# Gated cross-attention with expert layer on one core: every engine's steps in a new straight-line order, queries in four quarter pieces

## What was changed

Loops are unrolled into one list of calls for each engine and the calls are put in another order. The queries of a batch, until now moved out of PSUM by halves (two copies, then two subtractions under one signal), are four pieces with a signal each; TensorE makes them in four calls too, each after its own place in the list. The output projection can be called in two parts. The waits on shared banks stand at other places in TensorE's list. Sizes, banks and the arithmetic of each step stay as they were.

```diff
@@ ScalarE @@
-            def queries(b, j):
-                act.wait_ge(q_ready, 2 * b + j + 1)
+            def queries(b, p):
+
+                j, g2 = divmod(p, 2)
+                act.wait_ge(q_ready, 4 * b + 2 * j + 2)
                 if b:
-                    act.wait_ge(s_ready, SB * TB * b)
-                for g2 in range(2):
-                    rows = slice(CT * g2, CT * (g2 + 1))
-                    copy_hi(q_both[rows, 2 * j:2 * j + 2, g2, :],
-                            q_bank[j][rows, :].rearrange("p (c n) -> p c n", c=2), q_hi_done)
...
+                    act.wait_ge(s_ready, SB * (TB * b - 1) + p + 1)
+                rows = slice(CT * g2, CT * (g2 + 1))
+                copy_hi(q_both[rows, 2 * j:2 * j + 2, g2, :],
+                        q_bank[j][rows, :].rearrange("p (c n) -> p c n", c=2), q_hi_done)
@@ VectorE @@
+            def queries(b, p):
+                j, g2 = divmod(p, 2)
+                dve.wait_ge(q_hi_done, 4 * b + p + 1)
+                rows, other = slice(CT * g2, CT * (g2 + 1)), slice(CT * (1 - g2), CT * (2 - g2))
+                low(q_both[other, 2 * j:2 * j + 2, g2, :], q_bank[j][rows, :].rearrange("p (c n) -> p c n", c=2),
+                    q_both[rows, 2 * j:2 * j + 2, g2, :]).then_inc(q_lo_done, 1)
...
-            queries(0, 0)
-            for t in range(TB):
-                tile_stats(1, t)
-            batch_variance(1)
-            queries(0, 1)
...
-            for j in range(SB):
-                row_max(0, j)
-                take_off(0, j)
-                if j == 2:
-                    tokens_T(1, 0)
+            row_max(0, 0)
+            take_off(0, 0)
+            queries(0, 2)
+            queries(0, 3)
+            row_max(0, 1)
+            row_max(0, 2)
+            take_off(0, 1)
+            row_max(0, 3)
+            tokens_T(1, 0)
+            take_off(0, 2)
+            take_off(0, 3)
+            tile_stats(2, 0)
+            tokens_T(1, 1)
...
             softmax_sums(0, 0)
...
             softmax_sums(0, 1)
-            for j in range(SB):
-                row_max(1, j)
-                take_off(1, j)
-                if j == 0:
-                    tokens_T(1, 1)
-                    softmax_sums(0, 2)
-                if j == 1:
-                    softmax_sums(0, 3)
-                if j == 2:
-                    queries(1, 0)
...
+            queries(1, 0)
+            queries(1, 1)
+            softmax_sums(1, 0)
+            row_max(1, 3)
+            attention(0)
@@ TensorE @@
-            def queries(b, j):
+            def queries(b, j, i):
 
                 pe.wait_ge(xT_lo_done, TB * (b + 1))
...
             def scores(t, j):
 
                 b, h = divmod(t, TB)
+                if h == 0:
+                    pe.wait_ge(q_lo_done, 4 * b + j + 1)
+                    pe.wait_ge(q_mask_done, 4 * b + j + 1)
                 if h == 0 and j % 2 == 0:
-                    pe.wait_ge(q_lo_done, 2 * b + j // 2 + 1)
-                    pe.wait_ge(q_mask_done, 4 * b + j + 2)
...
             scores(0, 0)
-            pe.wait_ge(wv_in_s, 16)
+            scores(0, 1)
             values_of(0)
-            scores(0, 1)
-            values_of(1).then_inc(v_ready, 1)
+            scores(0, 2)
             tokens_T(1, 0)
-            scores(0, 2)
             scores(0, 3)
+            values_of(1)
+            tokens_T(1, 1)
+            scores(1, 0)
             probs_T(0, 0)
-            scores(1, 0)
-            tokens_T(1, 1)
             scores(1, 1)
             scores(1, 2)
-            pe.wait_ge(xT_lo_done, 2 * TB)
+            pe.wait_ge(xT_lo_done, 4)
             probs_T(0, 1)
-            queries(1, 0)
-            scores(1, 3)
+            queries(1, 0, 0)
             pe.wait_ge(pT_done, 2)
             probs_T(0, 2)
             probs_T(0, 3)
...
+            queries(1, 0, 1)
+            pe.wait_ge(pT_done, 4)
+            queries(1, 1, 0)
+            denominators_T(0)
+            scores(1, 3)
+            pe.wait_ge(q_hi_done, 6)
+            pe.wait_ge(q_lo_done, 6)
+            attention(0)
+            queries(1, 1, 1)
+            out_projection(0, (0, 1))
+            out_projection(0, (2, 3))
+            scores(2, 0)
```

More of the change, by code:

```diff
@@ L321, in first_keys @@
[L321 to L328, removed]
@@ L347, in values @@
+            def values(b, h):
                 if b:
                     pool.wait_ge(pv_ready, TB * b)
[L349 to L367, removed]
@@ new lines, in head_constant @@
+            def head_constant():
+                then(pool.memset(head_of_four[:], SCALE))
+                for g2 in range(2):
+                    rows = head_of_four[64 * g2:64 * (g2 + 1), :]
+                    then(pool.affine_select(out=rows, in_=rows, compare_op=ALU.is_ge, fill=0.0,
+                                            base=0, pattern=[[-DH, HG]], channel_multiplier=1))
+                    signal(pool.affine_select(out=rows, in_=rows, compare_op=ALU.is_ge, fill=0.0,
+                                              base=DH - 1, pattern=[[DH, HG]], channel_multiplier=-1), consts, 4 + g2)
@@ L373, in _ @@
                                           .to_broadcast([CT, DC, HG, CT]), 1.0, 0.0, ALU.mult, ALU.add), key_idents, g2 + 1)
-            first_keys()
-            rstd_batch(1)
[L376 to L393, removed]
+            rstd_batch(0)
@@ new lines, in _ @@
+            keys_lo(2, 1, 1)
+            keys_lo(2, 1, 2)
+            keys_lo(2, 1, 3)
+            rstd_batch(3)
+            root2(2)
+            values(2, 0)
+            values(2, 1)
+            root2(3)
+            keys_hi(3, 0)
+            keys_hi(3, 1)
+            keys_hi(3, 2)
+            keys_hi(3, 3)
+            keys_lo(3, 0, 0)
+            keys_lo(3, 0, 1)
+            keys_lo(3, 0, 2)
+            keys_lo(3, 0, 3)
+            keys_lo(3, 1, 0)
+            keys_lo(3, 1, 1)
@@ L396, in _ @@
+            keys_lo(3, 1, 2)
+            keys_lo(3, 1, 3)
+            root2(4)
+            values(3, 0)
+            values(3, 1)
+            root2(5)
+            root2(6)
+            root2(7)
         @block.scalar
@@ L505, in _ @@
             tokens_T(0, 0)
             tokens_T(0, 1)
+            split_wq(0)
+            all_keys()
+            split_wq(1)
             split_wq(2)
             split_wq(3)
[L509 to L525, removed]
@@ L629, in _ @@
[L629 to L641 removed]
+            queries(1, 3)
+            exps(1, 3)
@@ new lines, in _ @@
+            exps(2, 2)
+            probs_T(2, 0)
+            gated_T(0)
+            exps(2, 3)
+            queries(2, 0)
+            tokens2_T(1)
+            queries(2, 1)
+            queries_beside_mask(2, 0)
+            queries_beside_mask(2, 1)
+            probs_T(2, 1)
+            probs_T(2, 2)
+            probs_T(2, 3)
+            exps(3, 0)
+            exps(3, 1)
+            denominators(2)
+            exps(3, 2)
+            exps(3, 3)
+            attention(2)
+            router(1)
@@ new lines, in _ @@
+            attention_hi(2)
+            queries(2, 2)
+            gated_T(1)
+            queries_beside_mask(2, 2)
+            queries(2, 3)
+            normalise(3, 0)
+            queries_beside_mask(2, 3)
+            denominators(3)
+            tokens2_T(2)
+            probs_T(3, 0)
+            probs_T(3, 1)
+            probs_T(3, 2)
+            normalise(3, 1)
+            probs_T(3, 3)
+            attention(3)
+            exps(4, 0)
+            exps(4, 1)
+            attention_hi(3)
@@ new lines, in _ @@
+            router(2)
+            tokens_T(3, 0)
+            exps(4, 2)
+            tokens_T(3, 1)
+            probs_T(4, 0)
+            gated_T(2)
+            exps(4, 3)
+            tokens2_T(3)
+            probs_T(4, 1)
+            exps(5, 0)
+            exps(5, 1)
+            exps(5, 2)
+            exps(5, 3)
+            queries(3, 0)
+            queries_beside_mask(3, 0)
+            queries(3, 1)
+            denominators(4)
+            probs_T(4, 2)
+            probs_T(4, 3)
@@ new lines, in _ @@
+            queries_beside_mask(3, 1)
+            attention(4)
+            router(3)
+            attention_hi(4)
+            gated_T(3)
+            queries(3, 2)
+            queries_beside_mask(3, 2)
+            queries(3, 3)
+            queries_beside_mask(3, 3)
+            exps(6, 0)
+            tokens2_T(4)
+            probs_T(5, 0)
+            probs_T(5, 1)
+            probs_T(5, 2)
+            denominators(5)
+            probs_T(5, 3)
+            exps(6, 1)
+            attention(5)
@@ new lines, in _ @@
+            router(4)
+            exps(6, 2)
+            attention_hi(5)
+            probs_T(6, 0)
+            exps(6, 3)
+            gated_T(4)
+            probs_T(6, 1)
+            denominators(6)
+            probs_T(6, 2)
+            tokens2_T(5)
+            probs_T(6, 3)
+            attention(6)
+            exps(7, 0)
+            attention_hi(6)
+            exps(7, 1)
```

(286 more changed lines are left out.)

838 lines of the change are left out of this document (395 added, 443 removed).

## The program it belongs to

```
x: (4, 256, 512) f32, ctx: (4, 64, 512), mask: (256, 64) bool; 32 heads of 16, 8 key groups of 4 heads; 64 experts of rank 8
n = layernorm(x); q = n @ w_q.T; k = ctx @ w_k.T; v = ctx @ w_v.T        # k, v: 8 groups of 16
p = softmax(where(mask, q k.T / 4, min)); a = (p v) @ w_out.T
x = x + tanh(g_xattn) * a
n = layernorm(x); s = (n @ Wq_w.T) @ keys.T                               # 64 router scores
gate = softmax over the 16 largest of s, 0 elsewhere
z = (n @ A_w.T) as (64, 8) * gate[:, None]; x = x + tanh(g_ffn) * 2 * (z @ B_w.T)
```

## The kernel as it stood

| what | value |
|---|---|
| median of three runs | 189.71 us (189.16 to 190.21) |
| profiled execution | 191.18 us, span 189.5 us, mean granted TensorE clock 0.981 |
| busy TensorE matmuls / VectorE / ScalarE / GpSimd | 167.4 / 156.5 / 98.9 / 69.7 us |
| score matmuls (L1044), idle before them for VectorE's subtraction (L707) | 6.0 us |
| TensorE idle by stretch: 0 to 20, 20 to 40, 40 to 60 us | 4.2, 4.8, 3.5 us |
| 60 to 160, 160 to 175, 175 to 189.5 us | 4.9, 0.5, 4.2 us |

### Profiler output for the unedited kernel

How to read it: one execution, slowest core, us unless ns; L and a number is a source line. 1 busy time by engine, 2 the same in 40 slices (tenths; PEclk the granted TensorE clock), 3 DMA queues, 4 the chain that set the end, 5 groups by cost and what they waited for, 6 DMA issues and landing times.

```text
span 189.5 us, 3563 instructions
## 1 busy us (share of the span) xinstructions
PE 167.4 (88%) x1320; PEld 147.3 (78%) x1320; DVE 156.5 (83%) x346; ACT 98.9 (52%) x180; POOL 69.7 (37%) x126
## 2 busy tenths in 40 slices
PE   5689955879959899998699999997999989999893
PEld 5578945778839789997599789986897877778781
DVE  1369999928799999999896999988979999838951
ACT  2079867547567717845575447561753467320310
POOL 7637489988889207801301048201010100101000
PEclk9999998589999999999999999999999999999999
DMA  5997003230010001000010001000010010001002
GB/s 207 275 351 277 16 25 133 102 131 6 18 41 0 0 3 55 0 3 0 0 49 12 0 0 55 3 0 0 3 57 0 2 55 3 3 0 55 0 0 111
DMA packets 5376, 9.72 MB, mean 51 GB/s; under 512 B 992, under 2 KB 1248, under 8 KB 5232
## 3 DMA queue, kind: packets, MB, share of 16 engines
q1 hardware_dynamic: 4496, 8.07, 12.3%
q10 hardware_dynamic: 864, 1.44, 2.0%
HBM read 7.41 MB, written 2.10 MB: 50 GB/s over the span
## 4 chain that ended last, share of the span: by engine, by line
PE 47%; DVE 35%; ACT 5%; DMA 5%; issue 4%; POOL 2%; ACTq 1%; POOLq 0%; DVEq 0%
PE ps_m L231 7%; PE ps_m L232 7%; PE ps_m L233 7%; DMA wq<-in_wqT 5%; PE ps_t L1062 5%; DVE probs L707 4%; DVE q_both L656 4%; DVE smax L697 4%; PE ps_t L1002 4%; PE ps_m L1077 3%; PE ps_s L231 3%; PE ps_s L233 2%; PE ps_s L232 2%; DVE x L776 2%; DVE stats L783 2%
## 5 line engine op out<-in xcount | busy, mean ns | idle before, releaser
L445 ACT ACTIVATE probs<-probs 128x512 f32<-128x512 f32 x32 | 20.1, 633 | 26.8 <-DVE probs L707 26.7
L298 POOL TENSOR_SCALAR veps<-mv 128x1 f32<-128x1 f32 (+1 forms) x12 | 2.7, 226 | 68.9 <-DVE mv L784 56.2
L1044 PE MATMUL ps_s<-kb_hi,q_both 128*128 128x256 f32 x64 | 18.2, 312 | 6.0 <-DVE probs L707 6.0
L707 DVE TENSOR_TENSOR probs<-ps_s,smax 128x512 f32<-128x512 f32 x32 | 21.9, 686 | 0.7
L697 DVE TENSOR_REDUCE smax<-ps_s 128x8 f32<-128x512 f32 x32 | 21.6, 674 | 0.0
L717 DVE TENSOR_REDUCE den<-probs 128x8 f32<-128x512 f32 x32 | 20.5, 676 | 0.9 <-ACT wk L458 0.8
L231 PE MATMUL ps_m<-aw_hi,x2T_hi 128*128 128x288 f32 x56 | 17.3, 309 | 1.3 <-DVE x2T_lo L656 1.3
L1044 PEld LDWEIGHTS ps_s<-kb_hi,q_both 128*128 128x128 f32 x64 | 12.3, 192 | 7.7 <-DVE probs L707 7.1
L1045 PE MATMUL ps_s<-kb_lo,q_mask 128*128 128x256 f32 x64 | 16.6, 287 | 0.0
L233 PE MATMUL ps_m<-aw_hi,x2T_lo 128*128 128x288 f32 x56 | 16.6, 296 | 0.0
L1062 PE MATMUL ps_t<-ident,probs 128*128 128x128 f32 x100 | 14.9, 281 | 1.8 <-ACT probs L445 1.0
(11 more groups left out here) (177 smaller groups left out, 515.1 us busy)
## 6 DMA issues: line engine op xcount, KB each, us to landing
out_x<-x SPq DMA_DIRECT2D x8, 256.0 KB, 2.0
x<-in_x SPq DMA_DIRECT2D x3, 512.0 KB, 12.8
w_raw<-in_woT SPq DMA_DIRECT2D x1, 1024.0 KB, 12.0
w_raw<-in_aT SPq DMA_DIRECT2D x4, 256.0 KB, 3.0
w_raw<-in_bT SPq DMA_DIRECT2D x4, 256.0 KB, 3.0
wq<-in_wqT SPq DMA_DIRECT2D x2, 256.0 KB, 8.3
wq<-in_wqT ACTq DMA_DIRECT2D x2, 256.0 KB, 9.1
x<-in_x SPq DMA_DIRECT2D x1, 256.0 KB, 3.0
```

Of the source, the lines that this page charges most:

```text
L445: act.activation(view, view, ACT.Exp).then_inc(exp_done, 1)
L707: dve.tensor_tensor(bank_probs(t, j).rearrange("p g (h s) -> p g h s", s=CT), score_bank[j][:].rearrange("p (g h s) -> p g h s", g=2, s=CT ...
L1044: pe.matmul(to, q_both[:, c, g2, cols], kh, start=True, stop=False)
```

## Forecast, written ahead of the run

The prediction took TensorE to bound the kernel, with VectorE close behind. From 189.7 us it took 2.5 us for earlier tokens and first maximum and 1.0 us for clock, giving 186.2 us, range 182.0 to 190.8 us.

## Timing with the edit

New time over old: 0.9595, so faster.

The kernel after the change takes 182.34 us (median of 4 runs, 181.97 to 182.63) against 189.96 us for the kernel before in the same comparison (189.16 to 190.95). The ratio is 0.9595, with a 95% interval of 0.9545 to 0.9646: 7.6 us faster.

What follows compares the result with a forecast made beforehand.

Steps and rivals of the forecast that it cites:

- both terms of the sum: 2.5 us from batch 1's earlier tokens and first maximum, and 1.0 us of clock, both around the early hole.
- no order can gain where TensorE is full: From 100 to 120 us TensorE is busy 19.99 of 20 us, so no order of the same work can gain.
- Counting nothing for the later part: TensorE idle 4.9 us between 60 and 160 us, 4.2 us from 175 us: no gain, new waits and fillings balance.
- early term of 2.5 us: Batch 1's second-half transposed tokens about 1.9 us earlier, plus 0.6 us for the first maximum moved ahead of query subtractions.
- clock term of 1 us: From 30 to 40 us, granted clock 0.66 loses about 3.4 us of full-speed work; 1 us counted as regained.
- rightly given no gain of their own: Quarter pieces may shorten VectorE's 3.34 us wait, but mostly in the time already counted for the earlier tokens.
- slower case: New order holds TensorE for a misplaced 0.69 us VectorE step in each of eight tiles: 191.7 us; slower's chance 0.23.

Runs made afterwards that it cites:

- the cut at 60 us: Lists of old and new order exchanged at some 60 us: new then old 190.16 us, old then new 187.85 us.

## Afterwards

### Why the prediction was wrong on the size

The main cause: the new order of the later part (the lists of TensorE, VectorE and ScalarE from about 85 us on, exchanged together) closes waits that cost TensorE about 4 us from 80 us to the end: it is idle there for 8.9 us with the old lists and 4.2 us in the kernel after. With the old order up to 85 us and the new one behind, the kernel took 184.60 us against 189.22 us, 4.6 us of the 7.6 us that the whole change brings. With the new order up to 85 us and the old one behind it took 187.88 us, 1.3 us less. The two shares (2.65% and 0.83%) make 3.5% of the measured 4.05%; the remainder is within the uncertainty of the three ratios. Which moves within the later lists carry the 4.6 us stays open.

The prediction was 186.2 us, faster, with 182.0 to 190.8 us as the range. The measured 182.34 us has the right side and lies just inside the range, but the gain is more than twice the 3.5 us forecast, and both terms of the sum stood in the early stage, which brought the smaller part. That the time still fell inside the range is owed to the width of the range.

- **That no order can gain where TensorE is full was right.** From 100 to 120 us TensorE is busy for 19.99 us before and 20.00 after.
- **Counting nothing for the later part, because new waits and new fillings should balance, is the step that failed.** TensorE's idle time between 60 and 160 us went from 4.9 to 0.8 us, and the exchange of the order from 85 us on, the part put at nothing, brought 4.6 us. The prediction called both engines full between 60 and 160 us, although these 4.9 us stood in its own table. The rows to ask were TensorE's waits in that stretch: 1.67 and 0.75 us before the fourth score piece of tiles 4 and 6, and 0.81 us for a low part. The first kind repeats in each even tile because a loop repeats one order (1.71 us at tile 2), and a full engine beside such waits does not stop a new order from closing them.
- **The early term of 2.5 us, for batch 1's transposed tokens coming earlier, was mis-sized.** They did come early, at 29.54 instead of 34.15 us (32.97 us with the quarter pieces in the old order), but what they were to bring forward did not move: VectorE's subtraction of the queries made from them starts at 37.72 us, against 37.32 us with the quarter pieces in the old order. TensorE's idle time between 20 and 60 us stayed at 8.7 us (8.3 before). Of its waits there in the kernel after, 6.0 us end with a step of VectorE, which is busy for 9.75 and 9.48 us of each ten from 20 to 40 us. The whole new start, up to 85 us and with its clock, is worth 1.3 us with the old order behind it and 2.3 us with the new one, where the sum had 3.5 us.
- **The clock term of 1 us was nearly nothing.** The granted clock averaged 0.66 from 30 to 40 us before (between the levels of 2.4 and 1.2 GHz, after a stretch in which TensorE was busy for 6.78 of 10 us) and 1.00 after. With 48 small matmuls in the old order's gaps the clock was 1.00 there too and the time 189.28 us against 189.19 us. The Trainium skill, "TensorE: Matmul & The Clock Gate", section Terms, puts the penalty of slow-clock time at that time times the share of clock withheld; by that, some 3.4 us here as an estimate. The trace shows 2.2 us of it at its place: with the clock held, VectorE's query subtraction started that much sooner, measured from its step on the transposed tokens. The median shows none of it, and among the executions of the kernel before those at full clock took 189.18 us in the median against 189.59 us at 0.98. The measurement decides: TensorE waited 3.3 us between 45 and 56 us, against 2.2 us before.
- **The quarter pieces alone were rightly given no gain of their own.** In the old order they took 189.52 us, ratio 1.0009. VectorE's wait of 3.34 us before the query subtraction was 0.19 us in that kernel, and the time did not follow.
- **The slower case, a misplaced VectorE step that holds TensorE in every tile, did not come with the change.** Something like it can happen: three partial moves in the old order, at two tiles each, gave ratios of 1.0049, 1.0039 and 1.0142, with new waits of 0.7 to 1.5 us, for VectorE in part and for ScalarE in part.

Why a single wait was not worth its length, as far as the traces show it: the engines form a loop. VectorE subtracts scores, normalises the residual and makes the low part; TensorE needs the low part for the expert columns; VectorE then waits for these before the router. In the old order VectorE did all maxima and subtractions of the next tile first and then stood for 1.27 us before the router of tile 2, whose scores TensorE made in the second half of the expert columns. The new later order makes that half first (at 94.06 instead of 96.99 us behind the same start), takes the sums of the older tile first (its reciprocal 7.2 us earlier) and keeps subtractions of the next tile back to fill such places. The Trainium skill, "Perfetto Trace Analysis", section Optimization Strategy, advises finding the gaps of the limiting engine and what blocks them. That did find the waits here, but filling the wait of TensorE before the fourth score piece, with moves on one, two or three engines, gave nothing (ratios of 1.0049, 1.0039 and 1.0142). None of the three made the router's half first, so whether that single exchange was the missing piece was not shown; only the exchange of all later lists brought the gain.

### What to carry to other kernels

When two engines are both over 80% busy (88% and 83% here) and wait for each other in turn, a gap on one is not priced by its length: look whether the engine that ends it has idle time of its own in the same stretch, and what ends that. Where an engine makes two pieces and only one of them is awaited, look which it makes first. For a reordering, add up the idle time of the limiting engine by stage and take the late, repeated waits as seriously as the large early hole, which may belong to another engine. When you exchange halves of two orders to price them, cut where both have done the same steps; the cut at 60 us opened waits of 2.9 and 2.6 us, as much as it was to measure, and the one at 85 us none.

### What the runs showed of the hardware

A full clock can be had without a gain. The 48 matmuls of 128x128 in bf16 kept the granted clock at 1.00 from 30 to 40 us, where it had averaged 0.66, and the kernel's time did not change (ratio 0.9993). In the same way the kernel with the old start and the new later order, whose clock averaged 0.96 up to 80 us, was 3.3 us faster than the one with the new start and the old later order, whose clock was 1.00 there. The low clock shows in the records: in the kernel before, matmuls of the same shape (128x128 by 128x256) follow each other every 0.21 us at 36 us and every 0.12 us at 39.5 us. So TensorE's busy time (167.4 us before, 164.5 after, for the same 1320 matmuls) is no count of work when two profiles are compared.
